# Self-attention in a decoder layer: the score maxima go side by side, with one semaphore per side

**Trace summary.** How to read it: one execution, slowest core, us unless ns; L and a number is a source line. 1 busy time by engine, 2 the same in 40 slices (tenths; PEclk the granted TensorE clock), 3 DMA queues, 4 the chain that set the end, 5 groups by cost and what they waited for, 6 DMA issues and landing times. The chain is left out here.

```text
span 1944.9 us, 46493 instructions
## 1 busy us (share of the span) xinstructions
PE 1752.6 (90%) x16808; PEld 990.7 (51%) x16808; DVE 1400.0 (72%) x3433; ACT 1174.9 (60%) x2285; POOL 1097.9 (56%) x1102
## 2 busy tenths in 40 slices
PE   5999999999999999979999999878899999779994
PEld 2666767667767677733333333222343344346663
DVE  5867666666776667466887787756799888657677
ACT  2756656666666666537887787763666666435552
POOL 2766666666666666635433443023667776646664
PEclk9999999999999999979999999897999999889998
DMA  6432323223332333413333322201001100224465
GB/s 199 106 67 67 67 57 67 65 60 72 75 71 63 70 75 69 68 51 55 66 67 66 66 57 35 42 12 33 23 28 56 60 32 26 88 68 133 118 212 196
DMA packets 102545, 141.36 MB, mean 73 GB/s; under 512 B 16400, under 2 KB 66352, under 8 KB 102320
## 3 DMA queue, kind: packets, MB, share of 16 engines
q1 hardware_dynamic: 95408, 119.44, 25.9%
q0 software_dynamic: 6912, 18.95, 2.8%
HBM read 53.77 MB, written 33.90 MB: 45 GB/s over the span
## 5 line engine op out<-in xcount | busy, mean ns | idle before, releaser
L821 POOL TENSOR_TENSOR a_P_lo<-a_PR,a_P_hi 128x384 f16<-128x384 f32 (+1 forms) x384 | 379.4, 1003 | 268.1 <-ACT a_PR L630 124.7
L1469 DVE TENSOR_REDUCE x_NM<-x_pm 128x1 f32<-128x512 f32 x512 | 322.5, 684 | 91.2 <-PE x_pm L1208 88.7
L739 DVE CUSTOM_DVE_ANT_0 a_pm<-a_pm,a_causal 128x128 f32<-128x128 f32 (+3 forms) x512 | 243.3, 511 | 131.4 <-PE a_pm L511 126.6
L1389 ACT ACTIVATE x_PR<-x_pS 128x512 f32<-128x512 f32 x512 | 281.6, 598 | 79.8 <-PE x_pS L1224 74.6
L630 ACT ACTIVATE a_PR<-a_pS 128x384 f32<-128x384 f32 (+1 forms) x384 | 202.1, 526 | 146.4 <-PE a_pS L535 143.8
L633 ACT ACTIVATE a_P_hi<-a_pS 128x384 f16<-128x384 f32 (+1 forms) x384 | 203.0, 529 | 26.7 <-PE a_pa L554 26.6
L1236 PE MATMUL x_pa<-x_PR,x_V 128*32 128x256 f32 x2048 | 163.1, 403 | 0.4 <-ACT x_PR L1389 0.4
L511 PE MATMUL a_pm<-a_KA,a_QA 128*128 128x128 f16 (+3 forms) x512 | 124.5, 303 | 38.6 <-issue 20.2
L533 PE MATMUL a_pS<-a_QA,a_KA 128*128 128x512 f16 (+3 forms) x512 | 152.8, 302 | 1.9 <-ACT a_P_hi L633 1.3
L534 PE MATMUL a_pS<-a_QB,a_KB 128*128 128x512 f16 (+3 forms) x512 | 148.6, 303 | 0.0
L552 PE MATMUL a_pa<-a_V_hi,a_P_hi 128*128 128x65 f16 x1280 | 135.8, 194 | 0.9 <-POOL a_P_lo L821 0.8
(11 more groups left out here) (410 smaller groups left out, 5007.3 us busy)
## 6 DMA issues: line engine op xcount, KB each, us to landing
a_QA<-a_nat_q_hi SPq DMA_DIRECT2D x128, 128.0 KB, 2.3
first_keys<-sent SPq DMA_DIRECT2D x80, 129.0 KB
a_KA<-a_nat_k_hi SPq DMA_DIRECT2D x64, 128.0 KB, 2.3
a_KA<-a_nat_k_lo SPq DMA_DIRECT2D x64, 128.0 KB, 2.4
a_QB<-a_nat_q_lo SPq DMA_DIRECT2D x64, 128.0 KB, 2.4
a_KB<-a_nat_k_hi SPq DMA_DIRECT2D x64, 128.0 KB, 2.3
e_ga<-back SPq DMA_DIRECT2D x16, 512.0 KB
first_keys<-in_w SPq DMA_DIRECT2D x12, 512.0 KB
```

What stands on the lines that cost most here:

```text
L739: eng.tensor_tensor_reduce(out=pm[i % 2][:, 0:n], in0=pm[i % 2][:, 0:n], in1=causal[:, T - n:T], scale=1.0, scalar=NEG, op0=ALU.add, op1=A ...
L821: eng.tensor_tensor(P16[1][:, m % RH, 0:n], PR[:, m % RF, 0:n], P16[0][:, m % RH, 0:n], ALU.subtract).then_inc(s_el, 1)
L1389: eng.activation(PR[:, kc, j, :], pS[i % 2][:, :], ACT.Exp, scale=SCALE).then_inc(s_e, 1)
L1469: eng.tensor_reduce(NM[:, v % 2, c:c + 1], ring_bank("max", v, n)[:, :], AX.X, ALU.max, negate=True).then_inc(s_red, 1)
```

**Old kernel.**

| what | value |
|---|---|
| median of 3 runs | 1943.97 us (1941.51 to 1946.72) |
| profiled execution: its own time, its span | 1946.62 us, 1944.9 us |
| TensorE matmul busy | 1752.6 us, 90% of the span |
| VectorE, ScalarE, GpSimd busy | 72%, 60%, 56% |
| from 60 to 820 us (self-attention): TensorE busy, granted clock | 718.55 of 760 us, 0.99 |
| same stretch: VectorE, ScalarE, GpSimd busy | 516.33, 460.98, 497.20 us |
| line 511, MX matmuls | 512 of them, 124.5 us busy, 38.6 us idle before them |
| line 739, VectorE maxima | 512 of them, 243.3 us busy |

**Computes.**

```python
# x: (8, 512, 256) float32, 16 heads of width 64
x = x + self_attention(layernorm(x))       # the part the change touches, causal:
    q, k, v = x @ w_q.T, x @ w_k.T, x @ w_v.T      # per head
    a = where(causal, q @ k.T / sqrt(64), -inf)    # (512, 512) per head
    y = softmax(a) @ v;  out = y @ w_o
x = x + cross_attention(layernorm(x), ctx)
x = x + ffn(x)                              # attention and a mixture of experts
```

**Modification.** The 16 MX matmuls of a unit take both pairs of side 0 first and then both of side 1. Semaphores count the copies into QA and KA by side instead of by tensor, four copies each. TensorE waits for side 0 before matmul 0 and for side 1 before matmul 8. Maxima are stored in the order in which they are made. The other users of the old semaphores (ScalarE and VectorE, before they overwrite the parts that are copied) wait for both sides of the unit before. The order of the copies and the planned times stay.

```diff
-    s_cq, s_ql, s_ck, s_ckb = ([sem(f"{n}0"), sem(f"{n}1")] for n in ("q_placed", "q_lo_placed", "k_placed", "k_hi_placed"))
+    s_own = [[sem(f"side{side}_placed{p_}") for side in range(2)] for p_ in range(2)]
+    s_ql, s_ckb = ([sem(f"{n}0"), sem(f"{n}1")] for n in ("q_lo_placed", "k_hi_placed"))
...
     def column(i):
-        j, t = i // TT, i % TT
-        c = ((j % 2) * 2 + j // 2) * TT + t
-        return slice(c, c + 1)
+        return slice(i, i + 1)
+
+    def sides_placed(eng, u):
+        for side in range(2):
+            after(eng, s_own[u % 2][side], NOWN * (u // 2 + 1))
...
# scores_for_max (TensorE)
-                j, t = i // TT, i % TT
-                side, pair = j % 2, j // 2
+                t, pair, side = i % TT, i // TT % 2, i // TT // 2
+                if i % (2 * TT) == 0:
+                    eng.wait_ge(s_own[par][side], NOWN * (u // 2 + 1))
                 if i == 0:
-                    eng.wait_ge(s_cq[par], NCQ * (u // 2 + 1))
-                    eng.wait_ge(s_ck[par], NCK * (u // 2 + 1))
                     after(eng, s_ne, u)
...
# projections (ScalarE)
-                if c == 0:
-                    after(eng, s_cq[1 - u % 2], NCQ * ((u + 1) // 2))
+                if c == 0 and u:
+                    sides_placed(eng, u - 1)
                 elif c == 2:
-                    after(eng, s_ck[1 - u % 2], NCK * ((u + 1) // 2))
                     after(eng, s_ckb[1 - u % 2], NCKB * ((u + 1) // 2))
...
# projections (VectorE)
                 elif c == 2:
-                    after(eng, s_ck[1 - u % 2], NCK * ((u + 1) // 2))
+                    sides_placed(eng, u - 1)
...
# copies (SyncE)
-                    eng.dma_start(QA[rows, u % RQ, side, :, :], nat[0][0][own, :, :]).then_inc(s_cq[par], 16)
+                    eng.dma_start(QA[rows, u % RQ, side, :, :], nat[0][0][own, :, :]).then_inc(s_own[par][side], 16)
...
-                eng.dma_start(KA[own, par, side, :, :], nat[0][1][own, :, :]).then_inc(s_ck[par], 16)
+                eng.dma_start(KA[own, par, side, :, :], nat[0][1][own, :, :]).then_inc(s_own[par][side], 16)
...
-                eng.dma_start(KA[sides[1 - side], par, side, :, :], nat[1][1][own, :, :]).then_inc(s_ck[par], 16)
+                eng.dma_start(KA[sides[1 - side], par, side, :, :], nat[1][1][own, :, :]).then_inc(s_own[par][side], 16)
```

More of the change, by code:

```diff
@@ L315, in self_attention @@
     US = GH * NS
-    NCQ, NQL, NCK, NCKB = 4 * 16, 2 * 16, 4 * 16, 2 * 16
+    NOWN, NQL, NCKB = 4 * 16, 2 * 16, 2 * 16
     def slot_width(sl):
@@ L655, in next_stage @@
                 if c < 2:
-                    eng.wait_ge(s_ck[1], NCK * NU // 2)
+                    sides_placed(eng, NU - 1)
                     eng.wait_ge(s_ckb[1], NCKB * NU // 2)
                 else:
-                    eng.wait_ge(s_cq[1], NCQ * NU // 2)
+                    sides_placed(eng, NU - 1)
                 eng.activation(nat[0][1 - c // 2][:, c % 2, :], pp[1][:, :], ACT.Relu).then_inc(s_ph, 1)
```

**After the run.** The edit saved 0.99% of the run time.

| | before | after |
|---|---|---|
| median of 4 runs | 1943.53 us (1941.51 to 1946.72) | 1924.02 us (1918.58 to 1930.28) |
| ratio, 95% interval | | 0.9901 [0.9879, 0.9923] |
| profiled execution: time, span | 1946.62, 1944.9 us | 1930.28, 1928.5 us |
| first maximum of cross-attention starts | 835.53 us | 823.68 us |
| TensorE busy from 60 to 820 us | 718.55 us | 723.40 us |

Of the 16.4 us between the two profiled spans, 11.9 are there when the next stage starts.

A forecast was written before the change was run, and what follows sets the result against it. TensorE was taken to set the pace from 60 to 820 us; about 12 us saved over 28 units, less 2 us for what other waits give back, made 1934 us, with a range of 1927 to 1943 us.

The forecast's parts named there:

- the unnamed wait: TensorE before a unit's MX matmuls: 28 waits, 20.2 us together, taken for the last copy of the keys' low part.
- the wait that is saved: Before each unit's first matmul: the smaller of idle time and 0.6 us, mean 0.42 us, about 12 us over 28 units.
- what is given back: Other waits in the units were to take back 2 us of the 12 us saved.
- the 10 that were forecast: Whole kernel: about 12 us saved before the first matmuls, less 2 us for other waits, giving 1934 us.
- a stretch with a busy TensorE: From 60 to 820 us TensorE sets the pace, busy for 718.55 of 760 us, with 41 us idle.
- The feared way to a slower result: VectorE's two added semaphore waits delay the keys' split by some 0.2 us in 32 units: about 1950 us; slower, chance 0.05.

**Why the prediction had the direction right and the size too small.**

**The main cause.** The gain comes from TensorE standing for less time before the first of the 16 maximum matmuls of a unit, because it waits there for the copies of one side only. This is paid twice: by the wait, and by the clock behind it. With both kernels ended after self-attention the change is worth 13.8 us (849.62 to 835.85). In their profiled executions the waits before the first maximum fall from 23.2 to 9.4 us. All idle time of TensorE, up to the last maximum matmul, falls from 45.4 to 39.1 us, and its busy time, with the same matmuls, from 733.4 to 725.6, as the time at half clock falls from 27.3 to 10.2 us: 6.3 and 7.9 us. The clock's share varies: some 6 us over all five runs of each, by their granted clocks, and 4.7 of 11.7 us in the profiled pair of whole kernels.

**Right: what the unnamed wait was.** The prediction took 28 waits that the profile could not name, 20.2 us, for the last copy of the low part of the keys. After the change the waits that are left there bear that name. The landings in the trace of the kernel before say the same: in each of the 28 units with such a wait the first matmul starts 0.09 us after the copy for side 1 has landed. (In the unit where 4.16 us lay between issue and matmul, that copy took 3.6 us to land, against a median of 2.5.) With the maxima in the new order but the wait kept whole, the kernel took 1940.81 us, no gain (ratio 1.0013 [0.9984, 1.0043]); with the old order and the wait split it took 1923.95 us, all of it (0.9931 [0.9906, 0.9957]). The order was only a vehicle.

**Right in the sum, but not unit by unit: the wait that is saved.** The sum was the smaller of a unit's idle time and 0.6 us, 12 us over 28 units. These waits fell by 11.8 us between the profiled executions of the two whole kernels (20.2 to 8.4). In the trace of the kernel before the rule gives 12.3 us over these units, so the two from which the mean was taken stood well for the rest. In single units it fails: a wait of 2.25 us went altogether, as the copy for side 0 had landed 2.6 us before that for side 1, and one of 1.61 us shrank by only 0.18, as the copy for side 0 now took 4.2 us to land. That these cancel is luck.

**Wrong: what is given back.** 2 us were taken off for it. The copies of the maxima now arrive too late for the scores in nine units, 4.4 us against 0.7 before where the kernels end after self-attention, and the wait for VectorE grew by 2.2 us. With small changes elsewhere 7.5 of the 13.8 us that the first wait lost came back as other idle time. By idle time alone the stage would have gained 6.3 us, less than the 10 that were forecast; this error and the next have opposite signs, and in part they cancel.

**Wrong, and the step that failed: the clock was not in the sum.** The prediction read the profile's 60 to 820 us as a stretch with a busy TensorE and priced only idle time; a granted clock of 0.99 looks like nothing. But 0.01 of 760 us is 7.6 us (the trace has five stretches of 3.4 us at half clock in it), and that missing part hangs on the very waits that the change shortens. In the kernel before, a stand of 1.63 us is followed by a stretch of 3.4 us at 1.2 instead of 2.4 GHz, in which 256-column matmuls start 0.21 instead of 0.10 us apart. The Trainium skill, "TensorE: Matmul & The Clock Gate", section "HAM oscillation — how this bites in real kernels", describes this for waits for DMA of about 3 to 5 us: the clock falls in the wait, and the next matmuls start at the lower rate. The trace agrees that such a wait brings the lower clock, but 1.63 us were enough here, and the first matmuls behind it still ran at 1.00; the clock fell 1.6 us after the first of them had started. The same page, section "Terms", puts the penalty of the lower level at half the time spent there. Between the two kernels that end after self-attention the trace agrees, 7.9 us of busy time against half of 17.1; with the copies issued later it is less, 31.9 us against half of 78.5.

**What shows that the clock hangs on the waits.** When the copies were issued later, the waits grew by 46.9 us and the stage by 78.2, with 105.8 us at half clock instead of 27.3; of the stage's time up to the last maximum matmul 45.0 us more were idle and 31.9 more were busy, with the same matmuls. When constants were multiplied ahead of the wait in ten units where it was long, four stretches from 60 to 815 us became one. That run was not faster, though (853.45 against 849.62 us): the 7.6 us of extra matmuls cost what the clock gave, and five other units waited longer, for a reason that was not found. So no run shows the clock's gain without a shorter wait; that it is a part of the 13.8 us rests on the busy time of the same matmuls.

**What part of the 19.5 us stays open.** The stage explains 13.8. Between the profiled executions of the whole kernels 4.5 of 16.4 us arose behind self-attention, where the code is the same: 1109.4 us before and 1104.8 after. With the wait kept whole these stages took 1101.0 us, and with the wait split in the old order 1100.0, so they scatter by more than 4.5 us, and nothing ties the 4.5 to the split. The reference of the first comparison was four runs between 1941.5 and 1946.7 us; later runs of the same unchanged kernel had a median of 1939.62 us (21 runs) and 1937.20 us (another 8), and ran from 1928.9 us, at a granted clock of 0.964, to 1949.1, at 0.951. Against these medians the changed kernel's 1924.02 us is a gain of 15.6 or 13.2 us, close to the stage's 13.8. So the rest of the 19.5, and with it part of the miss, is likely the scatter of few runs; this is argued, not shown.

**The feared way to a slower result** was that the added waits on VectorE delay the keys' split. They stayed in the kernel that kept the wait whole, which took no measurable time more (1940.81 against 1939.62 us).

**What to carry to other kernels.**

Where one engine sets the pace, list its waits with their lengths, and read the granted clock in windows of a few microseconds behind the long ones: a mean of 0.99 over a stage can hide stretches at half clock that cost as much as the waits (here 7.9 us of busy time against 6.3 of idle time in one pair of executions). Price a long wait on TensorE above its length (with the copies issued later, 1.67 us of time for each microsecond), compare its busy time for the same matmuls before and after, and look for what the shortened wait uncovers next, here the copies of the maxima. A wait for a group of copies is worth splitting by what the first consumer needs; the order of the work need not change for it.

**What the runs showed of the hardware.**

All 57 stretches at half clock of the eight traces, from 20 us to the last maxima of self-attention, began during a stand of TensorE of 1.0 us or more, or within 2.5 us of its end; 48 lasted 3.4 us, nine 6.8. The reverse doesn't hold: of the 107 such stands 57 brought a stretch; in the kernel before, unit 14 stood for 2.25 us and no stretch followed, while a stand of 1.44 us four units earlier had one. The copies of the low part of the keys landed in a median of 2.5 us before and 2.4 after; the Trainium skill, "DMA: Bandwidth & Descriptors", section "Anatomy of one DMA — SWDGE (gpsimd) path", gives about 2.0 us plus the bytes at 436 GB/s, fitted to copies that GpSimd issues, 2.3 us for 128 KB as an estimate by that page. The median of these copies, which SyncE issues, agrees; single ones took up to 4.4 us. In the kernel before, the six waits of 1.4 us or more after the first unit all stand behind copies that took 3.5 us to 4.4 us; why these were late was not found.
